# First edge pass of a graph network: indices of four slots at once, a first turn without picked rows, and the clearing of the counts moved

**Profile.** How to read it: one execution, slowest core, us unless ns; L and a number is a source line. 1 busy time by engine, 2 the same in 40 slices (tenths; PEclk the granted TensorE clock), 3 DMA queues, 4 the chain that set the end, 5 groups by cost and what they waited for, 6 DMA issues and landing times.

```text
span 2171.1 us, 54559 instructions
## 1 busy us (share of the span) xinstructions
PE 1830.9 (84%) x14465; PEld 1470.4 (68%) x14466; DVE 1558.6 (72%) x4362; ACT 1092.9 (50%) x2591; POOL 1364.4 (63%) x1394
## 2 busy tenths in 40 slices
PE   2888888888888888885799999999999997599697
PEld 1655555555555555554688888888888886577486
DVE  7666666766666666664599999999999996445356
ACT  5677777777777777772222222222222223555352
POOL 4777777777777777772677777777777772311011
PEclk9999999999999999996799999999999997599899
DMA  7333333333333333331233333323332320000000
GB/s 216 84 92 90 90 87 91 92 91 91 87 90 89 92 92 91 87 86 30 44 68 64 68 67 65 68 65 68 63 68 63 69 63 20 25 7 12 12 12 18
DMA packets 210782, 150.70 MB, mean 69 GB/s; under 512 B 129625, under 2 KB 182078, under 8 KB 210621
## 3 DMA queue, kind: packets, MB, share of 16 engines
q0 software_dynamic: 54096, 96.42, 17.3%
q1 hardware_dynamic: 156108, 52.29, 10.0%
q10 hardware_dynamic: 544, 1.61, 0.2%
HBM read 141.95 MB, written 8.25 MB: 69 GB/s over the span
## 4 chain that ended last, share of the span: by engine, by line
issue 26%; DVE 25%; POOL 22%; PE 15%; DVEq 5%; ACT 4%; DMA 3%; ACTq 0%; POOLq 0%; SPq 0%; PEldq 0%; PEld 0%
POOL early L506 21%; DVE late L1553 10%; PE banks L1069 8%; DVE shared L1542 4%; DVE turns L1553 3%; DMA early<-table_x,idx 2%; DVEq L350 2%; PE banks L1122 1%; DVE turns L1528 1%; DVE early L1575 1%; PE banks L1017 1%; DVEq L1575 1%; DVE shared L1336 1%; DVEq L1587 1%; ACT turns L627 1%
## 5 line engine op out<-in xcount | busy, mean ns | idle before, releaser
L506 POOL DMA_INDIRECT early<-table_x,idx x735 | 717.2, 976 | 247.4 <-issue 225.3
L506 POOL DMA_INDIRECT turns<-table_msg,idx x588 | 571.5, 972 | 184.2 <-issue 180.3
L1017 PE MATMUL banks<-acc,late 125*128 125x240 bf16 x3528 | 388.1, 267 | 27.9 <-DVE turns L1560 27.9
L1017 PEld LDWEIGHTS banks<-acc,late 125*128 125x128 bf16 x3528 | 339.7, 99 | 49.9 <-issue 33.2
L901 PE MATMUL banks<-turns,early 128*128 128x200 bf16 x2352 | 236.7, 250 | 103.7 <-DMA early<-table_x,idx 103.5
L1427 DVE TENSOR_TENSOR counts<-counts,banks 125x625 f32 x196 | 157.9, 806 | 223.0 <-PE banks L901 211.9
L1553 DVE TENSOR_SCALAR late<-srow,nodes 125x512 bf16<-125x512 f16 x882 | 276.1, 381 | 50.2 <-issue 32.3
L901 PEld LDWEIGHTS banks<-turns,early 128*128 128x128 bf16 x2352 | 194.3, 98 | 167.7 <-DMA early<-table_x,idx 163.9
L1407 DVE TENSOR_SCALAR late<-iota,turns 128x626 bf16<-128x626 f16 x784 | 261.2, 396 | 64.4 <-issue 62.0
L586 ACT ACTIVATE idx<-indices 128x4 int32 (+1 forms) x392 | 77.3, 197 | 449.1 <-DVEq L1599 446.1
L627 ACT ACTIVATE turns<-iota,turns 128x200 bf16<-128x200 f16 x784 | 295.1, 451 | 0.1
(11 more groups left out here) (173 smaller groups left out, 2841.8 us busy)
## 6 DMA issues: line engine op xcount, KB each, us to landing
turns<-in_ea_t SPq DMA_DIRECT2D x196, 64.0 KB
early<-table_x,idx POOLq DMA_INDIRECT x735
shared<-in_src SPq DMA_DIRECT2D x49, 224.0 KB
turns<-in_src SPq DMA_DIRECT2D x49, 224.0 KB
turns<-table_msg,idx POOLq DMA_INDIRECT x588, 2.4
table_x<-late SPq DMA_DIRECT2D x5, 420.0 KB
x<-in_x_windows SPq DMA_DIRECT2D x5, 320.0 KB, 7.2
acc<-in_x_t SPq DMA_DIRECT2D x1, 1562.5 KB
```

The costliest lines, as they stand in the source:

```text
L506: pool.indirect_dma_start(rows[:, b, k, 0:TABW[l]] if l > 0 else xrows[:, b, k, :, :].rearrange("p m f -> p (m f)"), None, tables[l].ap(), ...
L1017: last = pe.matmul(picked[t], hot_of(w)[:, t, :], ypieces[:, w, :], start=(w == 0), stop=(w == NW - 1))
```

**Timings so far.**

| what | value |
|---|---|
| median of 3 runs | 2179.33 us (2176.66 to 2182.89) |
| the profiled execution's own time | 2172.88 us |
| span of its trace | 2171.1 us, mean granted clock 0.954 |
| busy over the span: PE, DVE, POOL, ACT | 84%, 72%, 63%, 50% |
| gathers of the first pass | 735, first at 26.78 us, last at 983.85 us |
| idle time of POOL ahead of the first pass's gathers | 247.4 us, 225.3 of it "issue" |

**Reference program.**

```python
# x: (3125, 128); weight: (8, 128, 128); edge_type in 0..7
hr = jnp.einsum('nd,rdo->rno', x, weight)
msg = hr[edge_type, src]
agg = jax.ops.segment_sum(msg, dst, num_segments=3125)
out = relu(agg + x @ self_loop_weight + bias)
x = layernorm(x + out)
# three more layers follow: an MLP message, attention, and a plain sum
```

**Modification.** The first pass's turn 0 gets 16 gathers and no picked rows (the 48 later turns use the pick as before, with source rows counted from turn 1: `PICKS0 = NI - 1`). ScalarE writes the indices of all four slots of turn 0 ahead of the pass. The five later stretches of the counts are cleared after those indices instead of between the pieces. TensorE runs the groups of slots 0 and 1 of turn 0 ahead of its wait for `xmoved`, and its loop starts at slot 2. ScalarE casts the next source row at the end of a turn instead of after slot 0.

```diff
@@ sync
             sp.wait_ge(s_ranges, 2)
-            load_sources0(PB0 * GE)
+            load_sources0((SLOTS + PB0) * GE)
...
-            with sp.Fori(0, NI - 1) as i:
+            with sp.Fori(0, PICKS0 - 1) as i:
                 sp.wait_ge(s_srow, i + 1)
-                load_sources0(i * (SLOTS * GE) + (SLOTS + PB0) * GE)
+                load_sources0(i * (SLOTS * GE) + (2 * SLOTS + PB0) * GE)
@@ gpsimd
             def gathers(l):
-                with pool.Fori(0, NI) as i:
+                if l == 0:
                     for b in range(SLOTS):
...
+                        gather_slot(l, 0, b, T)
+                with pool.Fori(0, PICKS0 if l == 0 else NI) as i:
+                    for b in range(SLOTS):
+                        gather_slot(l, i + 1 if l == 0 else i, b, by_pool(l, b))
@@ scalar
-                def iteration(i, more):
+                def iteration(i, picked=None, source=None, first=False, more=True):
 
                     for b in range(SLOTS):
...
                         if following:
-                            slot_indices(0, ahead[0] * SLOTS + ahead[1], ahead[1])
+                            if not (first and b < SLOTS - AHEAD):
+                                slot_indices(0, ahead[0] * SLOTS + ahead[1], ahead[1])
                             slot_keys(*ahead)
-                        if b == PB0 - 1:
-                            copy_picked(i)
+                        if b == PB0 - 1 and picked is not None:
+                            copy_picked(picked)
                         relation_sums(i, b)
                         if following:
                             relation_onehots(*ahead)
-                        if b == 0 and more:
-                            act.wait_ge(s_shot, i * NB + NB)
-                            source_row0(i + 1)
+                    if source is not None:
+                        act.wait_ge(s_shot, source * NB)
+                        source_row0(source)
 
                 act.wait_ge(s_idx_in[2], 16)
-                for b in range(AHEAD):
+                for b in range(SLOTS):
                     slot_indices(0, b, b)
+                for c in range(NC):
+                    zero_counts(c + 1)
...
                 source_row0(0)
-                with act.Fori(0, NI - 1) as i:
-                    iteration(i, True)
-                iteration(NI - 1, False)
+                iteration(0, source=1, first=True)
+                with act.Fori(0, PICKS0 - 2) as i:
+                    iteration(i + 1, i, i + 2)
+                iteration(NI - 2, PICKS0 - 2)
+                iteration(NI - 1, PICKS0 - 1, more=False)
@@ scalar, pieces of x
                 to_sbuf(xpieces[:, ws, 1, :], upper(xleft[c % 2])).then_inc(s_piece, 1)
-                zero_counts(c + 1)
             act.wait_ge(s_xrest[1], NC)
             relation_pass()
@@ tensor
-                    if picks:
-                        pick_ahead(i, b, more)
-
-                    pe.wait_ge(s_rows[0][b], i * (16 * by_pool(0, b)) + 16 * by_pool(0, b))
+                    if picks is not None:
+                        pick_rows(*picks)
+
+                    pe.wait_ge(s_rows[0][b], i * (16 * by_pool(0, b)) + 16 * T)
                     if b == PB0:
-                        pe.wait_ge(s_pread, i + 2)
+                        pe.wait_ge(s_pread, i + 1)
...
-                group(0, 0, picks=False)
+                pe.sem_inc(s_picked, 4)
+                group(0, 0)
+                group(0, 1)
                 pe.wait_ge(s_xpout, TURN * NC + TURN)
-                for q in range(PB0 + 1):
-                    pick_rows(0, q)
-                with pe.Fori(0, NI - 1) as i:
-                    for b in range(1, SLOTS):
-                        group(i, b)
-                    group(i + 1, 0, i)
-                for b in range(1, SLOTS):
-                    group(NI - 1, b, more=False)
+                with pe.Fori(0, PICKS0) as i:
+                    group(i, 2, picks=(i, 0))
+                    group(i, 3, picks=(i, 1))
+                    group(i + 1, 0, i, picks=(i, 2))
+                    group(i + 1, 1, picks=(i, 3))
+                group(NI - 1, 2)
+                group(NI - 1, 3)
                 products(NI - 1)
@@ vector
                     dve.wait_ge(s_picked, i * 4 + 4)
                     for q in {1: (0,), 2: (1, 2), 3: (3,)}[b]:
-                        source_onehots(i + 1, q)
+                        source_onehots(i, q)
...
                 group(0, 0, (0, 1), SLOTS)
-                for q in range(4):
-                    source_onehots(0, q)
```

More of the change, by code:

```diff
@@ L68 @@
 MOVED = 16
+PICKS0 = NI - 1
 ADDS_AFTER = {3: ((0, 1, 2), (3, 4)), 4: ((0, 1, 2, 3, 4), ())}
@@ L383, in edge_loads @@
                     if b == 0:
-                        sp.wait_ge(s_srow, i + (NI + 1))
+                        sp.wait_ge(s_srow, i + (PICKS0 + 1))
                         load_sources(sp, i * (SLOTS * GE) + (SLOTS + PB) * GE)
@@ L498, in _, with gather_slot @@
                 second_remainder(c)
+            def gather_slot(l, i, b, tiles):
+                hold(pool, "pool", s_iready[min(l, 2)], i * SLOTS + (max(l - 2, 0) * NG + b + 1))
+                for k in range(tiles):
+                    pool.indirect_dma_start(
+                        rows[:, b, k, 0:TABW[l]] if l > 0 else xrows[:, b, k, :, :].rearrange("p m f -> p (m f)"),
+                        None, tables[l].ap(),
+                        bass.IndirectOffsetOnAxis(ap=idx[:, b, k:k + 1], axis=0),
+                    ).then_inc(s_rows[min(l, 2)][b], 16)
             def gathers(l):
-                with pool.Fori(0, NI) as i:
+                if l == 0:
                     for b in range(SLOTS):
[L504 to L510, removed]
+                        gather_slot(l, 0, b, T)
+                with pool.Fori(0, PICKS0 if l == 0 else NI) as i:
+                    for b in range(SLOTS):
+                        gather_slot(l, i + 1 if l == 0 else i, b, by_pool(l, b))
             def counts_to_bf16(l):
@@ L601, in source_row @@
             def source_row(s):
-                act.wait_ge(s_src_in, s * TURN + (NI + 1) * TURN)
+                act.wait_ge(s_src_in, s * TURN + (PICKS0 + 1) * TURN)
                 act.activation(srow[:, :, :].rearrange("p t (c e) -> p t c e", c=SLOTS * T),
@@ L639, in source_row0, with copy_picked @@
                     last.then_inc(s_srow, 1)
-                def copy_picked(i):
-                    act.wait_ge(s_picked, i * 4 + 4)
+                def copy_picked(s):
+                    act.wait_ge(s_picked, s * 4 + 8)
                     to_sbuf(xrows[:, PB0, T - 1, :, :].rearrange("p m f -> p (m f)"), picked0).then_inc(s_pread, 1)
-                def iteration(i, more):
+                def iteration(i, picked=None, source=None, first=False, more=True):
                     for b in range(SLOTS):
@@ L699, in iteration @@
                         if b == 1 and more:
-                            act.wait_ge(s_shot, i * NW + (NI * NB + NW))
+                            act.wait_ge(s_shot, i * NW + (PICKS0 * NB + NW))
                             source_row(i + 1)
@@ L925, in pick_rows, with group @@
                     last.then_inc(s_picked, 1)
[L927 to L934, removed]
+                def group(i, b, before_rows=None, picks=None):
                     g, par = i * SLOTS + b, b % 2
@@ L1012, in pick_rows @@
                     if q == 0:
-                        pe.wait_ge(s_pread, s * 2 + (NI + 1))
-                    pe.wait_ge(s_shot, s * NW + (NI * NB + PQ[q + 1]))
+                        pe.wait_ge(s_pread, s * 2 + (PICKS0 + 1))
+                    pe.wait_ge(s_shot, s * NW + (PICKS0 * NB + PQ[q + 1]))
                     for w in range(PQ[q], PQ[q + 1]):
@@ L1540, in build @@
                     if b == PB:
-                        dve.wait_ge(s_pread, i * 2 + (NI + 3))
+                        dve.wait_ge(s_pread, i * 2 + (PICKS0 + 3))
                     dve.tensor_tensor(hbuf[:, par, :, 0:HID],
@@ L1549, in source_onehots @@
                 def source_onehots(s, q):
-                    dve.wait_ge(s_srow, s + (NI + 1))
+                    dve.wait_ge(s_srow, s + (PICKS0 + 1))
                     for w in range(PQ[q], PQ[q + 1]):
```

**Outcome.** Run time went down by 0.6%.

In the first comparison the kernel after took 2167.51 us (median of 6 runs, 2166.83 to 2171.48) and the kernel before, beside it, 2182.63 us (6 runs, 2176.66 to 2183.54): ratio 0.994, 95% interval 0.993 to 0.9951. Two later comparisons of the same two kernels gave 0.9979 (0.9968 to 0.999) and 0.9969 (0.9958 to 0.998), so the kernel is faster, but by 4.1 and 6.0 us there (medians) and by 15.1 us in the first (13 us by the ratio). The traced executions took 2172.88 us before and 2167.40 us after (spans 2171.1 and 2165.6 us).

A forecast was written before the change was run, and what follows sets the result against it. The prediction took GpSimd's gathers to bound the first pass. 11 us of idle time plus 1.5 us at the first gather minus 1.3 us for one more gather made 11 us: 2179.3 - 11 = 2168 us, range 2160 to 2175.

The forecast's parts named there:

- GpSimd bounds the pass; what it no longer idles comes off the time: GpSimd's gathers set the first pass's length, so it ends earlier only as far as GpSimd starts earlier or idles less.
- 11 us of idle time go: At the first pass's start, of GpSimd's 16.4 us of idle time beyond usual gaps, 5.5 us stay and 11 go.
- The first remaining wait: GpSimd's wait for the indices of turn 1 slot 0, behind group (0,0) and ScalarE's sums and one-hots: about 3.5 us.
- The next ones: GpSimd's waits for the indices of turn 1 slots 1 and 2, behind the first picks at about 51 us: another 2 us.
- 1.5 us for the clearing: Five clearings leave the pieces' path before the first gather; only about 1.5 us of 7 are gained there.
- One gather more costs 1.28 us: In turn 0 of the first pass, the added gather on GpSimd lengthens the pass by 1.28 us.
- The source row's cast is neutral, or at worst costs 14 us: In steady turns the moved cast, covered by four gathers instead of three, changes nothing; at worst it costs 14 us.
- The slowdown that the prediction feared: ScalarE's cast, ahead of slot 2's indices, comes some 0.3 us late in 48 turns: 14 us, 2183 us; chance of slower 0.05.
- The sum: Over the first pass: 11 + 1.5 - 1.3 = 11 us off, and nothing behind it gives that back.

**Why the prediction's time was met, and which of its terms were wrong.**

**Main cause of the measured gain.** GpSimd's gathers bound the first pass (235 in each 300 us, before and after), and GpSimd now idles less at the pass's start: 10.5 us beyond the usual gaps instead of 16.9 us. The first turn has no picked rows, so TensorE does its second group ahead of its wait for the read-back (the DMA that brings the pieces of x back from the table) instead of behind it, and ScalarE's next indices, which stand behind that group's sums, come sooner. In two more traces of the kernel after it was 10.6 and 8.9 us. The last gather started 5.9 us sooner in the trace, and the span was 5.5 us shorter.

Of the parts of the change, the early indices are not what does it: the indices of four slots ahead by themselves gave 2177.47 us against 2176.06 us before (ratio 1.0001), while the kernel after with only two slots' indices ahead, its cast and clearing still moved, kept the gain (0.9942). But the first turn without picks isn't enough by itself either. With ScalarE's cast of the source row put back to its old place, all the rest of the change gave 2177.49 us against 2176.06 us before in one comparison and 2173.23 us against 2174.78 us in another, neither told from nothing, where the whole change, beside the second, gave 2168.83 us; its two traces still idled only 12.4 and 11.6 us at the start. The cast's new place by itself, on the old order of the start, gave 1.9 us (interval 0 to 4 us). So neither part alone gave the 4.1 and 6.0 us that the whole gave beside the same runs of before. How the gain divides between them is open, as the first turn without picks was never timed alone.

**GpSimd bounds the pass; what it no longer idles comes off the time.** Right where it was tested by itself. Reading back a quarter of the pieces (and picking wrong rows in place of the others) took 5.7 us off the time while the idle time at the start fell from 8.9 us to 3.2 us. With the cast at its old place the idle time that the start saved did not come off: in its two traces longer gathers (30.1 and 27.7 us in sum beyond 0.945 us each, 22.6 us in the trace of before) and 2 to 3 us more behind the last gather stood against it.

**11 us of idle time go.** Mis-sized: 6.4 us went. The first remaining wait was forecast at about 3.5 us and was 3.4 us beyond the usual gap. The next ones, together forecast at 2 us, were 6.9 us. The forecast let the first picks start at 51 us, as before. But the read-back, started at 40.4 us, let TensorE go on at 54.4 us instead of 51.9 us before, and TensorE, after 6.8 us of idle time, took 0.63 us for a matmul of 500 columns instead of 0.38 us, with a granted clock of 0.58 from 52 to 60 us. Then ScalarE's sums and one-hots came before the next indices at 62.3 us.

The Trainium skill, "TensorE: Matmul & The Clock Gate", Part 1, says that the array falls to half its clock when it has been idle, 1.2 GHz instead of 2.4. The trace agrees: 0.63 us against 0.38 us for the same matmul.

That the read-back is the wait was shown by making it smaller. Why it came later is argued, not shown: more gathers run beside it. From 41 to 52 us GpSimd had 7 gathers instead of 3 and the share of busy DMA was 1.02 instead of 0.89. From the start of the read-back to TensorE going on it was 10.5 to 12.3 us in three traces with picks in the first turn, 12.0 to 14.8 us in six with sixteen gathers back to back and the whole read-back, and at most 11.3 us without picks but with only two slots' indices ahead, where GpSimd's gathers paused.

**1.5 us for the clearing.** Missed: the last piece was ready 1.5 us sooner, but the first gather started at 26.73 us instead of 26.78 us. With the clearing put back between the pieces it started at 26.26 us. The chain of pieces feeds the stores of the table, and the profile names them as what ended GpSimd's wait for the first gather. That the stores end no sooner because the DMA is busy is argued: its busy share in the first 26 us was 0.93 after and 0.84 before.

**One gather more costs 1.28 us.** Right: 1.25 us where nothing disturbs it.

**The source row's cast is neutral, or at worst costs 14 us.** Moved alone on the old kernel it gave 1.9 us (ratio 0.9991, interval 0.9981 to 1.0001), which allows neutral. In the new order neutral is wrong: its old place cost 4.4 us. The one pair of traces shows more of everything with the old place, 2.4 us of a wait for the indices of slot 3 and gathers that are longer in sum by 2.3 us, but the same kernel's traces differ by 4 us in that sum, so which of them costs the 4.4 us isn't shown. The slowdown that the prediction feared, late indices in each of 48 turns, did not come: no steady turn in the traces of after waits over 0.5 us.

**The sum.** By the terms as the traces measured them it is 6.4 us less of idle time, 1.25 us more for the gather, and 0.8 us less from first gather, steady waits and lengths together: 5.9 us off the pass and 5.5 us off the span. The forecast of 11 us stood between that and the 15.1 us of the first comparison's medians (13 us by its ratio). The later comparisons, 4.1 and 6.0 us, fit the traces' sum. So the forecast time of 2168 us was met by the measured 2167.5 us by luck: the mechanism was worth about half of what was forecast, and the rest of the first comparison's gain isn't explained by it. Before took 2182.6 us there and 2174.6 to 2176.1 us in the later comparisons, after 2167.5 us and then 2168.8 to 2170.5 us, and the only trace of before is of an execution of 2172.9 us. The largest thing that changes from one trace of the same kernel to the next is the summed extra length of the gathers, 22.5, 26.4 and 25.4 us in three traces of after; that is about half of what would be needed. Whether it made the slower executions of before can't be told without their traces.

**What to carry to other kernels.**

When an engine waits several times in a row at a start, follow each wait to what ends it before removing the first: giving GpSimd its indices earlier turned waits of 3.3, 11.0 and 3.0 us into one of 17.1 us and left the time as it was, while the change that also took the picks that block TensorE out of the first turn took 6.4 us off the same sum. A DMA that a new order makes run beside others should be priced at more than its old duration: here the read-back let TensorE go on 14.0 us after its start instead of 10.9 us. Parts of a change can also need each other, so each should be timed alone and taken out of the whole. And a gain of 0.3% should be timed in more than one comparison: here the same two kernels gave ratios from 0.994 to 0.998.

**What the runs showed of the hardware that was not expected.**

**A gather on GpSimd is held up by VectorE operations of two SBUF inputs, by when they begin.** The indirect DMA took 0.945 us in the usual case. In eleven traces (the kernels before and after, the latter three times, and seven with a part of the change or of the read-back taken away), all 488 gathers of more than 1.2 us after 100 us (30 to 55 in a trace) had VectorE's tensor-tensor of 128x504 (0.67 us, both inputs in SBUF) beginning close to their start:

| the tensor-tensor began | gathers | took |
|---|---|---|
| 0.61 to 0.64 us ahead of the gather | 457 | 0.94 to 0.96 us |
| 0.23 to 0.25 us ahead | 441 | 1.24 to 1.26 us, all |
| 0.04 to 0.06 us behind its start | 263 | 0.94 to 0.97 us |
| 0.07 to 0.08 us behind | 73 | 47 of them 1.57 or 1.58 us, 26 of them 0.96 to 0.98 us |
| 0.33 to 0.38 us behind | 779 | 0.94 to 0.98 us |

So it isn't the overlap by itself, and a few hundredths of a microsecond decide. Where only the add to the counts (L1432, 0.81 us, one input from PSUM) ran at a gather's start, 23 to 55 times in a trace, none took over 0.98 us. All that lengthens gathers added 22 to 30 us to the pass. There were 6, 7, 9 and 11 gathers of about 1.57 us in the four traces with ScalarE's cast of the source row behind the first group of a turn, and 1 to 4 in the seven with the cast at the turn's end. Their number doesn't set the summed length: it was 22.6 to 30.1 us in the four and 22.5 to 29.2 us in the seven.

The Trainium skill, "SBUF — State Buffer", "Who interferes with whom", states that a VectorE instruction with two SBUF inputs contends with a GpSimd instruction that reads SBUF, and that the shared pair of ports is an exclusive lock. The trace agrees that the two-input operation delays a gather, which reads its indices from SBUF. It does not show a lock that is held for the whole of both: the delays were 0.31 and 0.63 us, and an operation that began 0.3 us behind a gather's start neither delayed it nor was delayed (0.66 to 0.68 us wherever it fell).
